# A two-layer local-attention stage: layer ends interleaved, and the feed-forward's second product as three split passes one step later

### Which function is being tuned?

```python
DIM, DEPTH, HEADS, DIM_HEAD, WINDOW = 128, 2, 8, 64, 64
HID = int(DIM * 4 * 2 / 3)                      # 341
def _layer(x, wqkv, qs, ksc, wo, lg, lb, w1, b1, w2, b2):
    h = shift_token(x)                          # half of the channels moved by one token
    q, k, v = jnp.split(h @ wqkv, 3, axis=-1)
    ...                                         # heads, l2norm, scales, rotary
    o = local_attention(q, k, v)
    x = x + o @ wo
    h = shift_token(x)
    mu = h.mean(-1, keepdims=True)
    var = h.var(-1, keepdims=True)
    h = (h - mu) / jnp.sqrt(var + 1e-05) * lg + lb
    h = h @ w1 + b1
    a, g = jnp.split(h, 2, axis=-1)
    h = a * jax.nn.gelu(g, approximate=False)
    x = x + h @ w2 + b2
    return x
```

### What was edited?

The layer ends are interleaved: the first sequence's shifted tokens, norm and `hn` are made inside the last attention steps; the second layer's attention weights and tables are loaded and split during the first layer's feed-forward, by GpSimd, and its first shifted tokens are made before the feed-forward ends. The first feed-forward weight is split by GpSimd in the attention steps, and at the stage's start the load of the attention weights is issued first. The second product becomes three split passes: ScalarE makes the upper part `hm_hi`, GpSimd the rest `hm_lo`, and TensorE multiplies in step n+2 of a sequence, ahead of the first product of the next one. VectorE's and GpSimd's loop over the two layers is written out. In the stage before, GpSimd instead of VectorE splits the weight `w_f1` of each block.

```diff
-            if isinstance(n, int) and n == 4 and there[0]:
-
-                dve.wait_ge(w_f1_in, (blk + 1) * 16)
-                dve.tensor_copy(w_f1_hi[:, :], w_f1[:, :]).then_inc(w_hi_done, 1)
-                dve.wait_ge(w_hi_done, blk + 1)
-                dve.tensor_tensor(w_f1_lo[:, :], w_f1[:, :], w_f1_hi[:, :].bitcast(F32), ALU.subtract).then_inc(w_f1_split, 1)
             if there[6]:
...
+            if isinstance(n, int) and n == 4 and has(blk, n, 0):
+                pool.wait_ge(w_f1_in, (blk + 1) * 16)
+                apart(pool, g)
+                pool.wait_ge(h_mm, part_done(at - 5, FT - 1))
+                apart(pool, g)
+                pool.tensor_copy(w_f1_hi[:, :], w_f1[:, :]).then_inc(w_hi_done, 1)
+                pool.wait_ge(w_hi_done, blk + 1)
+                apart(pool, g)
+                pool.tensor_tensor(w_f1_lo[:, :], w_f1[:, :], w_f1_hi[:, :].bitcast(F32), ALU.subtract).then_inc(w_f1_split, 1)
 
         block_loop(pool, step)
...
     def _(sp):
+        sp.dma_start(w_qkv[:, :, :], w["wqkv"][0:1, :, :].rearrange("l p (t n) -> p (l t) n", t=3)).then_inc(wq_in, 16)
+        sp.dma_start(qks[:, 0, :], w["q_scale"][0:1, :].partition_broadcast(P)).then_inc(sc_in, 16)
+        sp.dma_start(qks[:, 1, :], w["k_scale"][0:1, :].partition_broadcast(P)).then_inc(sc_in, 16)
         sp.dma_start(tab0[:, :, :, :], w["tab"]).then_inc(cst_in, 16)
...
+        sp.wait_ge(wa_split, 1)
+        load_qkv(1)
+        sp.wait_ge(tabs, 1)
+        load_scales(1)
+        sp.wait_ge(wb_split, 1)
+        load_1(1)
         sp.wait_ge(res_done, CHUNKS + START)
-        load(1)
+        load_o(1)
         sp.wait_ge(f2_mm, B + 1)
-        load_ff(1)
+        load_2(1)
...
+                if isinstance(i, int) and (i, c) == (B, 2):
+                    pe.wait_ge(xn_done, sbase + (1 + START))
+                    transposes(1, lambda k: xn[:, k, :], [(k, k) for k in range(C)]).then_inc(u_mm, 1)
                 if three:
...
-            pe.wait_ge(wa_in, (l + 1) * 32)
+            def first_shifted():
+                pe.wait_ge(y_done, sbase + (1 + START))
+                for c in range(C):
+                    mm = pe.transpose(bank[:, 0, c * P:(c + 1) * P], y[:, c * P:(c + 1) * P], ident[:, :])
+                mm.then_inc(t_mm, 1)
+
             pe.wait_ge(wa_split, l + 1)
-            pe.wait_ge(x_done, sbase + START)
-            chunk_loop(pe, step_a, 3)
+            pe.wait_ge(wo_in, (l + 1) * 16)
+            pe.wait_ge(hn_split, sbase + START)
+            chunk_loop(pe, step_a, 3, after={(B, 0): first_shifted})
 
             def step_b(n):
                 at = sbase + n
@@ -874,6 +911,18 @@
                     for c in range(C):
                         mm = pe.transpose(bank[:, 0, c * P:(c + 1) * P], y[:, c * P:(c + 1) * P], ident[:, :])
                     mm.then_inc(t_mm, 1)
+                if in_range(n, 2):
+                    if isinstance(n, int) and n == 2:
+                        pe.wait_ge(wc_split, (l + 1) * HT)
+                        pe.wait_ge(res_done, base + (CHUNKS + START))
+                    pe.wait_ge(x_done, at + (START - 2))
+                    for k in range(HT):
+                        m = widths(k)
+                        pe.wait_ge(hl_done, (at - 2) * HT + (k + 1 + HT * START))
+                        mm = None
+                        for lhs, rhs, first, last in ((w_2_hi, hm_lo, True, False), (w_2_lo, hm_hi, False, False), (w_2_hi, hm_hi, False, True)):
+                            mm = pe.matmul(bank[:, 6, :], lhs[0:m, k, :], rhs[0:m, k, :], start=(k == 0 and first), stop=(k == HT - 1 and last))
+                    mm.then_inc(f2_mm, 1)
                 if in_range(n, 1):
                     pe.wait_ge(hn_split, at + START)
                     for k in range(HT):
@@ -888,19 +937,10 @@
                     for c in range(C):
                         mm = pe.transpose(bank[:, 1, c * P:(c + 1) * P], xn[:, c, :], ident[:, :])
                     mm.then_inc(u_mm, 1)
-                if in_range(n, 1):
-                    pe.wait_ge(x_done, at + (START - 1))
-                    for k in range(HT):
-                        m = widths(k)
-                        pe.wait_ge(hm_done, (at - 1) * HT + (k + 1 + HT * START))
-                        mm = pe.matmul(bank[:, 6, :], w_2[0:m, k, :], hm[0:m, k, :], start=(k == 0), stop=(k == HT - 1))
-                    mm.then_inc(f2_mm, 1)
-
-            pe.wait_ge(wb_in, (l + 1) * 48)
+
             pe.wait_ge(wb_split, l + 1)
-            pe.wait_ge(res_done, base + (CHUNKS + START))
             pe.wait_ge(on_done, base + (CHUNKS + START))
-            seq_loop(pe, step_b, 1)
+            seq_loop(pe, step_b, 3, first=1, drain=2)
 
...
+
+            def normalised(at):
+                act.wait_ge(u_mm, at + 2)
+                act.wait_ge(a_mm, at * HT + 1)
+                apart(act, g)
+                act.wait_ge(hn_split, at + START)
+                apart(act, g)
+                act.activation(hn_hi[:, :], bank[:, 1, :], ACT.Identity, bias=cols[:, bass.ds(l, 1), 8], scale=cols[:, bass.ds(l, 1), 7])
+                act.activation(hn[:, :], bank[:, 1, :], ACT.Identity, bias=cols[:, bass.ds(l, 1), 8], scale=cols[:, bass.ds(l, 1), 7]).then_inc(hn_done, 1)
 
             def step_a(i, c):
...
+                if isinstance(i, int) and (i, c) == (B, 2):
+                    normalised(sbase)
                 if two:
...
+            def upper_part(n, at, k):
+                m = widths(k)
+                act.wait_ge(hm_done, (at - 1) * HT + (k + 1 + HT * START))
+                act.wait_ge(f2_mm, at)
+                apart(act, g)
+                act.copy(hm_hi[0:m, k, :], hm[0:m, k, :]).then_inc(hh_done, 1)
+
             def step_b(n):
                 at = sbase + n
                 if in_range(n, 1):
@@ -969,16 +1028,14 @@
                         act.wait_ge(hm_done, (at - 2) * HT + (k + 1 + HT * START))
                         apart(act, g)
                         act.activation(gl[0:m, k, :], bank[0:m, 2 + 2 * (k % 2), :], ACT.Gelu, bias=cols[0:m, bass.ds(l, 1), 3 + k]).then_inc(gl_done, 1)
+                        if k:
+                            upper_part(n, at, k - 1)
                 if in_range(n, 0):
-                    act.wait_ge(u_mm, at + 2)
-                    act.wait_ge(a_mm, at * HT + 1)
-                    apart(act, g)
-                    act.wait_ge(hn_split, at + START)
-                    apart(act, g)
-                    act.activation(hn_hi[:, :], bank[:, 1, :], ACT.Identity, bias=cols[:, bass.ds(l, 1), 8], scale=cols[:, bass.ds(l, 1), 7])
-                    act.activation(hn[:, :], bank[:, 1, :], ACT.Identity, bias=cols[:, bass.ds(l, 1), 8], scale=cols[:, bass.ds(l, 1), 7]).then_inc(hn_done, 1)
-
-            seq_loop(act, step_b, 1)
+                    normalised(at)
+                if in_range(n, 1):
+                    upper_part(n, at, HT - 1)
+
+            seq_loop(act, step_b, 1, first=1, drain=1)
...
-            dve.wait_ge(wa_in, (l + 1) * 32)
-            split(w_qkv[:, :, :], w_qkv_hi[:, :, :], w_qkv_lo[:, :, :], wa_split, 1)
-            dve.wait_ge(tabs, l + 1)
-            shifted_tokens(0)
-            chunk_loop(dve, step_a, 4, last_apart=True)
-            dve.wait_ge(wb_in, (l + 1) * 48)
-            split(w_1[:, :], w_1_hi[:, :], w_1_lo[:, :], wb_split, 2)
-
...
-                        dve.wait_ge(f2_mm, at)
+                        dve.wait_ge(hl_done, (at - 2) * HT + (k + 1 + HT * START))
...
+                    elif n + 1 == B and l + 1 < L_DEPTH:
+                        dve.wait_ge(t_mm, at + 2)
+                        shifted_tokens(0)
...
-                elif in_range(n, 0):
-                    norm(n, at)
-                    shift_in(n + 1, at + 1)
-                    rest_of_hn(at)
...
+            def first_shifted():
+                dve.wait_ge(hs_done, did(base + CHUNKS - 1))
+                shift_in(0, sbase)
+
+            def first_norm():
+                dve.wait_ge(t_mm, sbase + 2)
+                layer_stats(dve, g, bank[:, 0, :].rearrange("p (c d) -> p c d", c=C), st, mv, bn_done, sbase + 1, mv_done)
+                norm(0, sbase)
+
+            if l == 0:
+                dve.wait_ge(wq_in, 16)
+                dve.tensor_copy(w_qkv_hi[:, :, :], w_qkv[:, :, :]).then_inc(split_hi, 1)
+                dve.wait_ge(split_hi, 1)
+                dve.tensor_tensor(w_qkv_lo[:, :, :], w_qkv[:, :, :], w_qkv_hi[:, :, :].bitcast(F32), ALU.subtract).then_inc(wa_split, 1)
+                shifted_tokens(0)
+            dve.wait_ge(tabs, l + 1)
+            chunk_loop(dve, step_a, 3, last_apart=True, after={(B, 0): first_shifted, (B, 1): first_norm})
+            shift_in(1, sbase + 1)
+            step_a(B, 3)
+            rest_of_hn(sbase)
+            seq_loop(dve, step_b, 2, first=1)
 
...
 
-            pool.wait_ge(sc_in, (l + 1) * 32)
-            pool.wait_ge(qn_done, base + START)
-            for qk in range(2):
```

(159 more changed lines are left out.)

### What did one profiled run look like?

How to read it: one execution, slowest core, us unless ns; L and a number is a source line. 1 busy time by engine, 2 the same in 40 slices (tenths; PEclk the granted TensorE clock), 3 DMA queues, 4 the chain that set the end, 5 groups by cost and what they waited for, 6 DMA issues and landing times. The chain is left out here.

```text
span 3848.0 us, 95186 instructions
## 1 busy us (share of the span) xinstructions
PE 3526.3 (92%) x25840; PEld 2444.1 (64%) x25841; DVE 3224.2 (84%) x10948; ACT 2886.8 (75%) x6075; POOL 1983.8 (52%) x2284
## 2 busy tenths in 40 slices
PE   7999859679999999999999995999998989999997
PEld 5777648545555555555555554777776567777755
DVE  6888556669898989898989985999997789999876
ACT  2333435589999999999999975999996479999834
POOL 1323337635454545454545555777773167777612
PEclk9999979889999999999999997999999999999998
DMA  1000111200000000000000000000000000000001
GB/s 32 11 10 11 45 67 51 78 12 2 7 2 7 2 7 3 6 3 6 3 6 3 3 1 25 1 0 0 0 0 12 0 7 0 0 0 0 0 0 44
DMA packets 58048, 45.11 MB, mean 12 GB/s; under 512 B 7389, under 2 KB 51490, under 8 KB 57762
## 3 DMA queue, kind: packets, MB, share of 16 engines
q1 hardware_dynamic: 53282, 34.06, 3.0%
q0 software_dynamic: 4608, 9.45, 0.9%
HBM read 30.38 MB, written 13.11 MB: 11 GB/s over the span
## 5 line engine op out<-in xcount | busy, mean ns | idle before, releaser
L270 PE MATMUL bank<-a_hid,a_w_f 128*128 128x512 f32 x1024 | 523.9, 594 | 0.0
L924 ACT ACTIVATE l_pb<-l_sm,l_nmx,l_rs 128x128 f32<-128x128 f32 x1024 | 494.3, 493 | 0.1
L380 ACT ACTIVATE a_hid<-bank,a_cols 128x512 f32<-128x512 f32 x512 | 347.3, 687 | 76.1 <-PE bank L46 74.9
L416 DVE TENSOR_SCALAR a_xn<-bank,a_mv,a_rstd 128x128 f32<-128x128 f32 x1024 | 347.8, 403 | 15.2 <-POOL a_rstd L500 5.9
L44 PE MATMUL bank<-a_x_lo,a_w_f_hi 128*128 128x512 f32 x512 | 343.4, 671 | 18.3 <-DVE a_x_lo L424 15.6
L500 POOL TENSOR_TENSOR a_rstd<-a_ve,a_mhalf 128x4 f32<-128x4 f32 x256 | 321.4, 1256 | 21.4
L498 POOL TENSOR_SCALAR a_ve<-a_mv 128x4 f32<-128x4 f32 x256 | 72.0, 281 | 447.0 <-DVE a_mv L75 447.0
L515 POOL TENSOR_TENSOR a_y<-a_att,xw_all 128x512 f32<-128x512 f32 x128 | 165.7, 1295 | 179.2 <-ACT a_att L398 179.2
L1021 DVE CUSTOM_DVE_ANT_0 l_sm<-bank,l_band 128x128 f32<-128x128 f32 x1024 | 234.0, 286 | 26.3 <-PE bank L797 21.9
L511 POOL TENSOR_TENSOR a_y<-a_ffo,xw_all 128x512 f32<-128x512 f32 x128 | 186.5, 1457 | 132.7 <-ACT a_ffo L386 132.6
L70 DVE BATCH_NORM_STATS2 a_st<-bank 128x6 f32<-128x128 f32 x1024 | 227.1, 284 | 22.4 <-PE bank L255 15.3
(11 more groups left out here) (303 smaller groups left out, 11288.2 us busy)
## 6 DMA issues: line engine op xcount, KB each, us to landing
l_xt<-in_L_attn_hidden_states SPq DMA_DIRECT2D x64, 64.0 KB, 1.8
x_tok<-xw_all SPq DMA_DIRECT2D x16, 256.0 KB, 2.3
gn_y<-y_tok SPq DMA_DIRECT2D x16, 256.0 KB, 2.9
a_w_f<-in_L_attn_Wf SPq DMA_DIRECT2D x16, 256.0 KB, 2.8
out_x<-n_xn SPq DMA_DIRECT2D x16, 256.0 KB, 2.3
ex_w<-in_L_ffn_W SPq DMA_DIRECT2D x8, 256.0 KB, 4.6
l_w_qkv<-in_L_ffn_wqkv SPq DMA_DIRECT2D x2, 768.0 KB, 4.2
ex_xin<-x_tok,src_all POOLq DMA_INDIRECT x72, 2.6
```

Source lines behind the costliest of these rows:

```text
L270: return pe.matmul(bank[:, F, :], w_f2[:, f, :], hid[:, f, :], start=(f == 0), stop=(f == FT - 1))
L380: act.activation(hid[:, f, :], bank[:, H + f % 2, :], ACT.Gelu_apprx_tanh, bias=col_f1(b, f)).then_inc(h_done, 1)
L416: last = dve.tensor_scalar(dst[:, c, :], tiles(src)[:, c, :], mv[:, i, c, 0:1], rstd[:, i, c:c + 1], ALU.subtract, ALU.mult)
L924: a = act.activation(pb[:, c % 2, h, :], sm[:, h, :], ACT.Exp, bias=nmx[:, h:h + 1], scale=rs[:, cc, h:h + 1], accum_out=psum[:, c % 2, h: ...
```

### What were the times without the change?

| what | value |
| --- | --- |
| time, median of 3 runs | 3849.35 us (3847.69 to 3850.32) |
| the profiled execution's own time | 3850.11 us |
| its span | 3848.0 us |
| busy share of the span: TensorE, VectorE, ScalarE, GpSimd | 92%, 84%, 75%, 52% |
| local stage, from its first to its last instruction, about | 2356 to 3800 us |
| feed-forward of layer 1, first pass to the last residual | 2948.64 to 3083.6 us |
| start to start of two split passes 128x512 in a feed-forward step | 0.23 us |
| start to start of two records of the second product there | 0.43 us |
| ScalarE's copy of 128x512 from a bank, mean | 0.59 us |

### What was predicted before the run?

The prediction took a loop through all engines to set the feed-forward step at 10.2 us instead of TensorE's 8.40: +55 us there, -35 at the ends, sum +20, giving 3868 us, range 3838 to 3892.

### What happened to the run time?

Change in run time: +1.4%.

The kernel after takes 3905.04 us (median; 3902.0 to 3909.26), the kernel before 3849.74 us beside it: the ratio is 1.0141, 95% interval [1.0129, 1.0154]. It is slower, by 1.4%.

What follows compares the result with a forecast made beforehand.

Steps and rivals of the forecast that it cites:

- the ends: Local stage's start and turns between attention and feed-forward: 9.5 us back twice, 8, some 5, about 3 from the weight split; -35.
- the price of the feed-forward: Local stage's feed-forward: +1.8 us a step over 15 steps in each of two layers, with the later drain, +55 us.
- The length of the loop: Feed-forward step, first pass through VectorE, ScalarE and GpSimd back to TensorE: 10.2 us against 8.40.
- The saving on TensorE: Feed-forward's second product, six 0.43 us records to nine passes 0.23 us apart: about 0.5 us less a step, not reaching the end.
- The weight split moved in the block before: Attention stage's weight split moved off VectorE: about 3 us back, counted within the -35.
- The other side that the forecast named: Feed-forward: parts and copies done under other waits, step near 8.4 us, ends alone count: 3815 us; chance of faster 0.16.

### Why the prediction had the direction and missed the size

The kernel became slower by 1.41% (ratio 1.0141 [1.0129, 1.0154]; 3905 us against 3868 forecast, above the range's 3892). The main cause is the second product's new place, one step later and ahead of the next first product, together with the parts made for it. It closes a loop through TensorE, VectorE, ScalarE and GpSimd that takes 10.45 us a step at full clock, where TensorE alone had set 8.40 us before. With the second product put back as one float32 product in its own step, and all else of the change kept, the kernel took 3815.0 us and its step 8.4: the feed-forward's change costs 90 us, the ends bring 35.

- **The step that failed: the price of the feed-forward, +55 us forecast, +84.2 in the profile.** The forecast priced 15 steps a layer at 1.8 us more each, 54 us, the drain behind the last step at about 1, and TensorE's clock at nothing. From the first pass of the first sequence to that of the last, these 15 steps became 46.4 us longer in layer 1 and 32.3 in layer 2. Of that, 30 steps at 2.05 us more at full clock make 61.5. Nearly all the rest is the clock, the term put at nothing: in 10 of layer 1's 13 loop steps TensorE, after standing still 2.5 to 3.0 us, ran passes 0.43 us apart instead of 0.23 for a while, 14.8 us in all, and layer 2's loop lost 2.3 us more that way. The drain, from the last first pass to the last residual, grew from 7.0 to 11.0 us in layer 1 and from 7.1 to 8.6 in layer 2, together 5.5: the last second product waits there, third by third, for GpSimd's subtractions, and in layer 1 part of it ran at the lower clock. 61.5 + 17.1 + 5.5 gives the 84. The 37 us by which the measured time exceeds the forecast are these 29 and 7 of the ends.
- **The length of the loop: the right path, a wrong sum.** The forecast followed the loop from TensorE's first pass over VectorE's work, ScalarE's parts and `hn`, and GpSimd's subtraction back to TensorE, and said 10.2 us a step. Its own terms, with `hn` counted twice as it says, add up to 10.5 to 10.8; a step at full clock took 10.45, along that path. The new subtraction, estimated at 1.05 to 1.3 us, takes 1.28 where nothing holds it back.
- **The saving on TensorE does not reach the end, as forecast.** The forecast said that nine split passes instead of six records of a float32 product save about 0.5 us a step, for nothing. TensorE's busy time went from 8.11 to 7.73 us in a step, and it waited 2.7 us of every 10.45.
- **Why the clock fell more in layer 1.** There GpSimd's subtraction starts 0.17 us before VectorE's copy to `y`, and the copy takes 1.40 instead of 0.42 us, all 14 times. With GpSimd alone delayed by two empty increments per subtraction the copy took 0.42 us again in 12 of 14 steps, the granted clock of layer 1's loop rose from 0.89 to 0.96 and the kernel took 3893.6 us, 11 less. The step at full clock is 10.45 us with either copy: the copy's extra microsecond costs nothing by itself, since the other arm of the loop, over GpSimd, ends later; it costs through the clock.
- **The ends, -35 us forecast.** In the kernel as changed they gave back 27.9: 10.0 at each turn from attention into the feed-forward (9.5 forecast), 5.5 at the turn to layer 2 (8 forecast; 3.5 us of TensorE's own issue stay there), 2.4 at the stage's start (5 forecast). The weight split moved in the block before gave nothing that can be told from the spread, where 3 were forecast: the block took 1565.3 us before, 1563.9 after, and 1564.9 to 1567.1 in four other kernels with the moved split. That the ends alone measured 35 us, with the old second product, is partly luck: that holds also 4.5 us by which the two feed-forwards themselves become shorter there, 132.2 and 131.9 instead of 134.2 and 134.4 us, and 1.9 us of attention.
- **The other side that the forecast named was not open.** It was that the step would stay near 8.4 us if the parts were made under other waits, for 3815 us. But with the float32 product and no parts at all, only in the new place, the step was 9.84 us and the kernel took 3866.5 us: VectorE's copies to `y` wait for its last product, the transposes for them, the second product stands behind the transposes and the next first product behind it. This second arm, which the forecast's loop left out, costs 51.6 of the 90 us, and the parts, made on top of it, the rest. With GpSimd's subtractions left out, and so the lower parts missing from the output, the kernel took 3865.9 us, about as much as without any parts. The 3815 us were measured only with the product back in its old place.

What stays open is the clock's fall. In layer 1, behind stands of 2.5 to 3.0 us, it fell in 10 of 13 loop steps; in layer 2 in two of 13, once behind a stand of 2.5 us and once behind one of 2.0. But behind 2.0 us it also fell in 11 of 26 steps of the kernel without the subtractions, whose step is shorter, and in 5 of 26 of the kernel with the float32 product in its new place. What decides it was not shown. Open too is what the three split passes with their parts would cost in the product's old place: no run tried that.

### What carries over to other kernels?

Before a product is moved a step later, follow every arm from the first pass of one step to the first pass of the next, also those that the change doesn't touch: the order in TensorE's stream alone made a loop of 9.84 us out of a step of 8.40. Where TensorE begins to wait within each step, price the clock too (a step of 10.45 us became 11.99), and price the drain by itself, as the last product waits there for all of its parts (5.5 us over two layers here). Add the terms of a loop again before using their sum. Overlapping the ends gave 27.9 us in the kernel as changed, and the same ends with the old loop made the whole 35 us faster.

### What did the runs show of the hardware that was not expected?

VectorE's copy of 64x511 and GpSimd's subtraction of 128x512 hinder each other, and here the order of their starts decided who paid. Where the subtraction started 0.17 us ahead, the copy took 1.40 us instead of 0.42, ending 0.29 us after the subtraction did. Where the copy started 0.03 us ahead, it took its 0.42 us and the subtraction 1.53 instead of 1.28. Without the subtractions every copy of layer 1's loop took 0.42. The Trainium skill, "SBUF — State Buffer", section "Who interferes with whom", states that VectorE's second pair of ports is shared with GpSimd as an exclusive lock, which copies can take and which whoever issues first keeps for its whole instruction. The trace agrees on which of the two is held back; by how long, it is only near: the held copy ended 0.29 us behind the subtraction, where alone it takes 0.42.

Where nothing held it back, GpSimd's subtraction of 128x512 took 1.28 us; VectorE's of the same size, for `hn_lo`, took 0.69.

At the turn to layer 2 TensorE stands 3.52 us with nothing to wait for that the profile shows, with the old second product (2.86 us) as with the new one; its cause was not shown. Before, it waited 9.06 us there for the first shifted tokens; making these earlier brought out this rest.
